# Engine orders, PSUM banks and the first transfers of a two-block attention kernel arranged anew

**Trace summary.** The page is one execution under the profiler, slowest core; times in us unless marked ns, Lnnn a source line. Parts: engine busy times, 40 slices in busy tenths (PEclk is TensorE's granted clock), DMA queues, the critical chain, the costliest instruction groups (busy, mean ns, idle before and its releaser), DMA issues.

```text
span 93.8 us, 2121 instructions; the slowest of 8 cores (91.5 to 93.8 us)
## 1 busy us (share of the span) xinstructions
PE 79.0 (84%) x901; PEld 58.2 (62%) x901; DVE 56.0 (60%) x132; ACT 39.8 (42%) x64; POOL 21.4 (23%) x37
## 2 busy tenths in 40 slices
PE   4997988736899999999999899299977899999900
PEld 1355655424686868686877686176654699999600
DVE  1003699998017596708598796699698951144070
ACT  6002021114895622387956133860894334544100
POOL 6800000733000052800000301850003307302030
PEclk9999999999999999999999999966999999999997
DMA  2789899789992000000000000000000000000101
GB/s 62 257 155 360 285 328 263 169 201 352 322 342 105 3 0 3 7 0 0 0 7 0 0 7 0 0 3 0 0 7 0 0 0 0 7 0 0 56 0 56
DMA packets 2889, 7.88 MB, mean 84 GB/s; under 512 B 704, under 2 KB 960, under 8 KB 2496
## 3 DMA queue, kind: packets, MB, share of 16 engines
q1 hardware_dynamic: 2880, 7.75, 27.4%
HBM read 7.48 MB, written 0.26 MB: 83 GB/s over the span
## 4 chain that ended last, share of the span: by engine, by line
PE 46%; DVE 26%; issue 8%; DMA 7%; POOL 4%; ACT 3%; SPq 1%; POOLq 1%; DVEq 0%
PE ps L243 44%; DVE rneg L739 9%; DMA qk<-in_qk 7%; POOL rstd L1097 4%; DVE xn L794 3%; DVE stats L785 2%; DVE negpad L748 2%; ACT probs L573 2%; PE ps L246 2%; DVE acc L760 1%; SPq L234 1%; DVE y L779 1%; DVE mv L788 1%; DVE context L768 1%; DVE ctxT L774 1%
## 5 line engine op out<-in xcount | busy, mean ns | idle before, releaser
L573 ACT ACTIVATE probs<-ps 128x1024 f32<-128x1024 f32 x24 | 23.3, 1028 | 10.7 <-PE ps L243 10.6
L1097 POOL TENSOR_TENSOR rstd<-vare,neg_half 128x1 f32<-128x1 f32 x8 | 5.4, 675 | 51.6 <-DVE vare L791 51.6
L757 DVE TENSOR_SCALAR probs<-probs 128x1024 f32<-128x1024 f32 x16 | 11.7, 743 | 0.5 <-ACT probs L573 0.5
L739 DVE TENSOR_REDUCE rneg<-ps 128x4 f32<-128x1024 f32 x8 | 9.3, 1217 | 0.5 <-PE ps L243 0.5
L760 DVE STREAM_TRANSPOSE acc<-ps 128x256 f32<-128x256 f32 x12 | 5.3, 438 | 6.5 <-PE ps L243 6.4
L243 PEld LDWEIGHTS ps<-ca_normT,w 128*128 128x128 f32 x64 | 8.3, 191 | 0.6 <-issue 0.2
L602 ACT ACTIVATE hidden<-ps,cols 128x128 f32<-128x128 f32 x16 | 5.5, 366 | 7.0 <-PE ps L243 6.8
L243 PE MATMUL ps<-ca_normT,w 128*128 128x128 f32 x64 | 8.5, 276 | 0.0
L243 PE MATMUL ps<-w,hidden 128*128 128x256 f32 x32 | 8.4, 380 | 0.0
L243 PE MATMUL ps<-probs,ca_v_ones 128*32 128x128 f32 x128 | 5.5, 313 | 0.6 <-DVE acc L760 0.6
L243 PEld LDWEIGHTS ps<-w,hidden 128*128 128x128 f32 x32 | 5.5, 191 | 0.4
(11 more groups left out here) (93 smaller groups left out, 131.5 us busy)
## 6 DMA issues: line engine op xcount, KB each, us to landing
w<-in_L_xattn_w SPq DMA_DIRECT2D x2, 1024.0 KB, 19.0
rows<-in_rows SPq DMA_DIRECT2D x1, 1152.0 KB, 14.1
sa_in<-in_sa_in SPq DMA_DIRECT2D x1, 768.0 KB, 8.9
ca_kv<-in_ca_kv SPq DMA_DIRECT2D x1, 512.0 KB, 9.4
xq<-in_xq SPq DMA_DIRECT2D x1, 384.0 KB, 3.0
ck<-in_ck SPq DMA_DIRECT2D x1, 384.0 KB, 5.9
qk<-in_qk SPq DMA_DIRECT2D x1, 256.0 KB, 6.7
l_wv<-in_L_xattn_Wv SPq DMA_DIRECT2D x1, 256.0 KB, 8.4
```

Source lines behind the costliest of these rows:

```text
L573: nc.scalar.activation(probs[2 * t + kt][:, 2 * p:2 * p + 2, :], ps[:, at:at + 2, :], ACT.Exp, scale=SCALE).then_inc(*ph.exp_done.next(t, ...
L739: nc.vector.tensor_reduce(rneg[:, t, half, 2 * p:2 * p + 2, :], ps[:, at:at + 2, :].rearrange("p j (e n) -> p j e n", e=EO), AX.X, ALU.max ...
L757: nc.vector.tensor_scalar(at, at, CLIP_LO, CLIP_HI, ALU.max, ALU.min).then_inc(*ph.clip_done.next(t, kt, p))
L1097: nc.gpsimd.tensor_tensor(rstd[:, t:t + 1], vare[:, t:t + 1], neg_half[:, t:t + 1], ALU.pow).then_inc(*rstd_done.next(t))
```

**Starting point.**

- measured, median of 3 runs: 97.89 us (95.54 to 98.92)
- profiled execution, its own time: 95.58 us
- its span, slowest core: 93.8 us (the cores: 91.5 to 93.8)
- PE, DVE, ACT, POOL busy: 79.0, 56.0, 39.8, 21.4 us
- chain that ended last: PE 46%, DVE 26%, issue 8%, DMA 7%, POOL 4%, ACT 3%
- one issue on the load queue in that chain: 0.37 to 0.43 us
- PE busy from 8.8 to 25 us (l0's maxima): 12.76 of 16.2 us
- PE busy from 25 to 39 us, from 39 to 54 us: 13.40 of 14.0, 14.52 of 15.0 us
- PE busy from 54 to 61 us, from 61 to 74 us: 5.30 of 7.0, 11.22 of 13.0 us
- granted TensorE clock: 1.00 but for 0.87 (61 to 74 us) and 0.97 (from 74 us)

**Task.**

```python
# x, ctx: (8, 256, 256) f32; 16 heads of 16; weights 256x256, w1 256x1024, w2 1024x256
def _L0_xattn_ref(v, k, q, ...):
    V, K, Q = split_heads(v @ Wv + bv), split_heads(k @ Wk + bk), split_heads(q @ Wq + bq)
    attn = jax.nn.softmax(einsum('bhqd,bhkd->bhqk', Q, K) / sqrt(d), axis=-1)
    out = merge(attn @ V) @ Wo + bo + q
    return gamma * (out - mu) * rsqrt(var + EPS) + beta
...
def _L1_xattn_ref(main_seq, condition_seq, mask, ...):
    # masked_softmax: e = exp(clip(scores, -50, 50)), masked rows zero, e / sum(e)
    a = mha(main_seq, main_seq, main_seq, sa_wq, sa_wk, sa_wv, sa_wo, mask)
    x = layer_norm(main_seq + a, g1, be1)
    a = mha(x, condition_seq, condition_seq, ca_wq, ca_wk, ca_wv, ca_wo, None)
    x = layer_norm(x + a, g2, be2)
    ff = gelu(x @ w1 + b1, approximate=False) @ w2 + b2
    return layer_norm(x + ff, g3, be3)
...
x = _L0_xattn_ref(ctx_1024, ctx_1024, x, ...)
x = _L1_xattn_ref(x, ctx_1024, mask_BxS_bf1, ...)
```

**Modification.** The arithmetic is the same. Three things are arranged anew: the bank table, the order of the instructions on TensorE, ScalarE, VectorE and GpSimd with the waits that go with it, and the load list, in which `first_cols` travels inside `xq0` and `cols` and `keep` inside `wo_l0`, and `ca_kv` goes behind `sa_in`. The nine matmuls on zeros at the start stay; none are put elsewhere.

```diff
-    "l0": {"q": (0, 3), "k": (1, 7), "v": (2, 6), "turn": (2, 3),
-           "max": {(0, 0): (4, 2), (0, 1): (6, 0), (1, 0): (4, 0), (1, 1): (6, 4)},
...
+    "l0": {"q": (0, 6), "k": (1, 7), "v": (2, 2), "turn": (3, 0),
+           "max": {(0, 0): (0, 2), (0, 1): (0, 4), (1, 0): (4, 6), (1, 1): (6, 0)},
+           "scores": {(0, 0): (4, 6), (0, 1): (2, 0), (1, 0): (0, 6), (1, 1): (2, 6)}, "acc": ((5, 1), (3, 2)),
...
-        loads = [("xq0", xq0[:], a["xq0"]), ("first_cols", first_cols[:], a["first_cols"]), ("ck0", ck0[:], a["ck0"]),
-                 ("qk1", qk1[:], a["qk1"]), ("wv_l0", w["l0"]["v"][:], a["L0_xattn_Wv"]),
+        loads = [("xq0", xq0_pack[:], a["xq0"]), ("ck0", ck0[:], a["ck0"]), ("qk1", qk1[:], a["qk1"]),
+                 ("wv_l0", w["l0"]["v"][:], a["L0_xattn_Wv"]),
                  ("first_rows", first_rows[:], a["first_rows"].to_broadcast((P, len(FIRST_ROWS), D))),
-                 ("ca_kv", ca_kv[:], a["ca_kv"]), ("x_rows", x_rows[:], a["x_rows"]),
-                 ("wo_l0", w["l0"]["o"][:], a["L0_xattn_Wo"]), ("cols", cols[:], a["cols"]),
-                 ("keep", keep_u8[:], a["keep"]), ("sa_in", sa_in[:], a["sa_in"]),
-                 ("rows", rows[:], a["rows"].to_broadcast((P, len(ROW_VECTORS), D))),
+                 ("x_rows", x_rows[:], a["x_rows"]), ("wo_l0", wo_pack[:], a["wo_l0"]), ("sa_in", sa_in[:], a["sa_in"]),
+                 ("ca_kv", ca_kv[:], a["ca_kv"]), ("rows", rows[:], a["rows"].to_broadcast((P, len(ROW_VECTORS), D))),
...
 # TensorE, l0's maxima and first scores
-            max_scores(1, 0)
+            max_scores(0, 0)
             project_half(l0, "k", 1)
-            pe.wait_ge(*l0.max_done.at(1, 0, 0))
-            max_scores(0, 0)
+            pe.wait_ge(*l0.max_done.at(0, 0, 0))
             pe.wait_ge(*l0.k_out.at(1))
-            pe.wait_ge(*l0.max_done.at(1, 0, 1))
             max_scores(0, 1)
             pe.wait_ge(loaded["wv_l0"], 16)
             pe.wait_ge(*l0.max_done.at(0, 0, 1))
             project_v(l0, 0)
             pe.wait_ge(*l0.max_done.at(0, 1, 0))
+            max_scores(1, 1)
+            pe.wait_ge(*l0.v_out.at(0))
             project_v(l0, 1)
-            pe.wait_ge(*l0.max_done.at(0, 0, 0))
-            pe.wait_ge(*l0.v_out.at(1))
-            max_scores(1, 1)
             pe.wait_ge(ident_ready, 1)
             pe.wait_ge(*l0.neg_low.at(0))
             turn_neg(0)
+            pe.wait_ge(*l0.max_done.at(1, 1, 0))
+            max_scores(1, 0)
+            pe.wait_ge(*l0.negT_out.at(0))
             pe.wait_ge(*l0.max_done.at(1, 1, 1))
+            scores(l0, 0, 1)
+            subtract_max(0, 1)
+            pe.wait_ge(*l0.max_done.at(1, 0, 1))
             scores(l0, 0, 0)
-            pe.wait_ge(*l0.negT_out.at(0))
             subtract_max(0, 0)
+            pe.wait_ge(*l0.exp_done.at(0, 1, 1))
             pe.wait_ge(*l0.neg_low.at(1))
             turn_neg(1)
...
 # TensorE, ff
+            pe.wait_ge(*gelu_done.at(1, 1))
+            up(1, 2)
+            down(1, 0)
+            pe.wait_ge(*ff_y.at(0))
             up(1, 3)
             pe.wait_ge(*gelu_done.at(1, 2))
...
 # VectorE, l0's maxima
-            row_max(1, 0, 0)
-            dve.wait_ge(*l0.max_full[1].at(1, 0))
-            row_max(1, 0, 1)
+            row_max(0, 0, 0)
             dve.wait_ge(*l0.max_full[1].at(0, 0))
             row_max(0, 0, 1)
             dve.wait_ge(*l0.max_full[0].at(0, 1))
             row_max(0, 1, 0)
-            row_max(0, 0, 0)
             dve.wait_ge(*l0.max_full[1].at(0, 1))
             row_max(0, 1, 1)
...
             neg_low_half(0)
+            dve.wait_ge(*l0.max_full[0].at(1, 1))
+            row_max(1, 1, 0)
             dve.wait_ge(*l0.max_full[1].at(1, 1))
             row_max(1, 1, 1)
-            row_max(1, 1, 0)
-            dve.wait_ge(*l0.max_done.at(1, 1, 0))
+            dve.wait_ge(*l0.max_full[0].at(1, 0))
+            row_max(1, 0, 0)
+            dve.wait_ge(*l0.max_full[1].at(1, 0))
+            row_max(1, 0, 1)
+            dve.wait_ge(*l0.max_done.at(1, 0, 1))
             neg_high_half(1)
...
 # VectorE, behind sa's first root
             add_eps(0, sa.eps, sa.var_done)
-            dve.wait_ge(*sa.exp_done.at(1, 1, 0))
-            clip(sa, 1, 1, 0)
+            dve.wait_ge(*sa.av_full.at(1, 1, 0))
+            turn_acc(sa, 1, 0)
+            dve.wait_ge(*sa.acc_turned.at(1, 0))
+            denominators(sa, 1, 0)
             dve.wait_ge(*sa.rstd_done.at(0))
             norm_rows(sa, 0)
...
 # GpSimd
-            pool.wait_ge(*l0.v_out.at(0))
-            add_bv(0)
             pool.wait_ge(*l0.v_out.at(1))
             add_bv(1)
             pool.wait_ge(loaded["x_rows"], 16)
+            pool.wait_ge(*l0.neg_low.at(0))
             first_residual()
+            add_bv(0)
...
             scale_rows(l0, 0)
+            pool.wait_ge(*l0.xg_done.at(0))
+            shift_rows(l0, 0)
             pool.wait_ge(*l0.var_done.at(1))
             root(1, l0.rstd_done)
-            pool.wait_ge(*l0.xg_done.at(0))
-            shift_rows(l0, 0)
...
             root(0, sa.rstd_done)
+            pool.wait_ge(*sa.xn_done.at(0))
+            scale_rows(sa, 0)
+            pool.wait_ge(*sa.xg_done.at(0))
+            shift_rows(sa, 0)
             pool.wait_ge(*sa.var_done.at(1))
             root(1, sa.rstd_done)
-            scale_rows(sa, 0)
             pool.wait_ge(*sa.xn_done.at(1))
             scale_rows(sa, 1)
-            pool.wait_ge(*sa.xg_done.at(1))
-            shift_rows(sa, 1)
-            shift_rows(sa, 0)
```

More of the change, by code:

```diff
@@ L39 @@
          "ca": ("L1_xattn_g2", "L1_xattn_be2")}
+COLUMNS = (len(COLS) - 1) * KT + FT
 BANKS = {
-    "l0": {"q": (0, 3), "k": (1, 7), "v": (2, 6), "turn": (2, 3),
-           "max": {(0, 0): (4, 2), (0, 1): (6, 0), (1, 0): (4, 0), (1, 1): (6, 4)},
[L45 to L53, removed]
+    "l0": {"q": (0, 6), "k": (1, 7), "v": (2, 2), "turn": (3, 0),
+           "max": {(0, 0): (0, 2), (0, 1): (0, 4), (1, 0): (4, 6), (1, 1): (6, 0)},
+           "scores": {(0, 0): (4, 6), (0, 1): (2, 0), (1, 0): (0, 6), (1, 1): (2, 6)}, "acc": ((5, 1), (3, 2)),
+           "out": (2, 2), "xnT": ((1, 7), (3, 0))},
+    "sa": {"q": (1, 1), "k": (0, 0), "v": (2, 0),
+           "scores": {(0, 0): (4, 6), (0, 1): (2, 4), (1, 0): (6, 2), (1, 1): (0, 6)}, "acc": ((0, 5), (4, 2)),
+           "out": (5, 0), "xnT": ((0, 1), (2, 3))},
+    "ca": {"q": (3, 2), "k": (6, 0), "v": (3, 0),
+           "scores": {(0, 0): (2, 4), (0, 1): (0, 6), (1, 0): (0, 4), (1, 1): (0, 2)}, "acc": ((6, 3), (7, 6)),
+           "out": (7, 7), "xnT": ((3, 1), (6, 0))},
+    "ff": {"up": {(t, f): bank for t, banks in enumerate(((6, 4, 5, 0, 7, 0, 4, 5), (3, 0, 0, 1, 0, 3, 4, 3)))
                    for f, bank in enumerate(banks)},
-           "down": (5, 2)},
+           "down": (1, 2)},
 }
@@ L365, in _ @@
             turn_neg(0)
+            pe.wait_ge(*l0.max_done.at(1, 1, 0))
+            max_scores(1, 0)
+            pe.wait_ge(*l0.negT_out.at(0))
             pe.wait_ge(*l0.max_done.at(1, 1, 1))
+            scores(l0, 0, 1)
+            subtract_max(0, 1)
+            pe.wait_ge(*l0.max_done.at(1, 0, 1))
             scores(l0, 0, 0)
[L368 removed]
             subtract_max(0, 0)
+            pe.wait_ge(*l0.exp_done.at(0, 1, 1))
             pe.wait_ge(*l0.neg_low.at(1))
             turn_neg(1)
[L372 to L374 removed]
+            pe.wait_ge(*l0.bv_added.at(1))
+            attend(l0, 0, 1, 1, first=True)
             pe.wait_ge(*l0.exp_done.at(0, 0, 1))
             scores(l0, 1, 1)
+            pe.wait_ge(*l0.negT_out.at(1))
             subtract_max(1, 1)
[L378 to L383, removed]
[L384 to L385 removed]
+            pe.wait_ge(*l0.bv_added.at(0))
+            attend(l0, 0, 0, 1)
+            pe.wait_ge(*l0.exp_done.at(0, 0, 0))
+            attend(l0, 0, 0, 0, first=True)
+            attend(l0, 0, 1, 0)
+            pe.wait_ge(*l0.acc_turned.at(0, 1))
+            pe.wait_ge(*l0.exp_done.at(1, 1, 1))
             scores(l0, 1, 0)
@@ L388, in _ @@
             pe.wait_ge(loaded["wo_l0"], 16)
+            pe.wait_ge(*l0.exp_done.at(1, 1, 0))
+            pe.wait_ge(*l0.ctxT_out.at(0, 1))
+            project_out(l0, 0, 1, first=True)
             pe.wait_ge(*l0.ctxT_out.at(0, 0))
-            project_out(l0, 0, 0, first=True)
-            pe.wait_ge(*l0.ctxT_out.at(0, 1))
-            project_out(l0, 0, 1)
+            project_out(l0, 0, 0)
             attend(l0, 1, 1, 0, first=True)
@@ L416, in _ @@
             turn_norm(l0, 1)
-            pe.wait_ge(*sa.q_out.at(0))
             scores(sa, 0, 0)
@@ L441, in _ @@
             scores(sa, 1, 1)
-            pe.wait_ge(*sa.exp_done.at(1, 0, 1))
-            project_half(ca, "k", 0)
+            pe.wait_ge(*sa.clip_done.at(1, 0, 0))
+            attend(sa, 1, 0, 0, first=True)
             pe.wait_ge(loaded["wo_sa"], 16)
@@ L466, in _ @@
             project_tile(ca, "q", 0)
+            pe.wait_ge(*sa.ctxT_out.at(1, 0))
```

(152 more changed lines are left out.)

297 lines of the change are left out of this document (139 added, 158 removed).

**Effect.** The edit saved 4.6% of the run time.

The changed kernel took 90.85 us (median of four, 90.72 to 91.32) against 96.72 us of the kernel before on the same chip (median of four, 95.10 to 98.92). The ratio is 0.954 with a 95% interval of 0.947 to 0.961, so it is faster by 4.6%, where 1.9% was forecast.

A forecast was written before the change was run, and what follows sets the result against it. TensorE was taken to bound most of the kernel. Terms of 0.4 + 0.8 + 0.5 - 0.2 = 1.5 us off the 97.89 us median gave 96.4, placed a little lower at 96.0 us; range 93.6 to 98.4 us.

The forecast's parts named there:

- l0's maxima: In l0, first scores wait behind six row maxima, not seven, tile 0's negatives behind four, not six: 0.8 us gained.
- the layer norms: Around the norms, two roots and two `norm_rows` cleared of work beside them: about 1.6 us on the chain, 0.5 us counted.
- discount: Around the norms, TensorE has other work meanwhile or finds the next wait, so about 1.6 us counts as 0.5 us.
- the clock: New bank table couples TensorE to gelu, residual and clip; waits open gaps, granted clock falls longer: 100 us; slower given 0.12.
- The start: At the start, one small transfer less ahead of the second half weights takes one issue away: about 0.4 us gained.
- The price of the cast: In l0, the cast took 1.31 us beside GpSimd's late additions, which move away; counted inside the 0.8 us for the maxima.
- The feed-forward phase: TensorE's 14.93 us of work stays; a new wait for the first residual before up(1, 3) may cost 0.2 us.

**Why the prediction was wrong.**

The forecast was 96.0 us, 1.9% faster, with a range down to 93.6; the kernel took 90.85 us, ratio 0.954. The direction was right, and the size was too small by more than half, because two terms of the sum were undersized (l0's maxima, and the layer norms by their discount) and a third, the clock, was not in the sum at all.

**The main cause.** GpSimd's elementwise instructions no longer lie beside VectorE instructions that work in SBUF. With nothing but GpSimd's instructions moved (and the waits that go with it), the old kernel came down from 78.67 to 76.61 us between its first row maximum and its last output rows. The changed kernel needs 75.94 there. So the moves give 2.06 of the 2.73 us, and in time a ratio of 0.961 (0.942 to 0.980), where the whole change gave 0.954. This is their worth in the old kernel. In the changed one GpSimd's order in l0 and sa, put back, costs only 0.6 us, and its addition behind the negatives was not put back. Three meetings made up the 2.06 us: the cast of tile 0's negatives in l0, 1.30 us beside a GpSimd addition of 1.26 us and 0.18 us without; `norm_rows` of tile 1 in l0 and in sa, 0.81 and 0.41 us; ca's first two clips, 2.38 us together beside two additions and 1.28 us without.

The starts show how they wait. On core 5 of the kernel before, GpSimd's addition and VectorE's cast:

```profile
17.36 1.26 POOL L1091 TENSOR_TENSOR resid_l<-x_rows,first_rows 128x512 f32<-128x512 f32 x1
```

```profile
17.37 1.29 DVE L748 CAST negpad<-rneg 128x16 fp32r<-128x16 f32 x1
```

The addition ended at 18.62 us, the cast at 18.66. So the cast stood until the other was through; had it only run slower, the two would not have to end together. The Trainium skill, page "SBUF — State Buffer", section "Who interferes with whom", says that VectorE in a mode that uses both port pairs and GpSimd exclude each other for a whole instruction, and that whichever issues first blocks the other; the trace agrees, with the cast ending 0.04 us after the addition. The row maxima, which read PSUM, took 1.21 to 1.23 us each with GpSimd beside them or not.

**The start: 0.4 us forecast.** The half weights landed 0.5 us earlier on the slowest cores (8.26 for 8.77 us), the first row maximum started on average 0.38 us earlier and on the slowest core 0.50 us. This term held, by the traces alone: the packing was not tried by itself. Over all profiled kernels, the first row maximum started at 10.66 us on average with the old load list (40 cores of five kernels) and at 10.01 with the new one (20 cores of three), on different chips.

**l0's maxima: 0.8 us forecast, 1.39 measured.** Two causes were put into one number. The GpSimd addition moved behind the negatives is worth 0.83 us by itself (78.67 to 77.84 us). The new order of the maxima is worth 0.56 us: with the old order put back in the changed kernel, it needs 76.49 us instead of 75.93. The traces have the same sum: on core 5 the first residual comes 19.82 us behind the first row maximum before and 18.43 after. The price of the cast was in the forecast, but it was not carried through as a term of its own.

**Layer norms: 1.6 us counted as touched, 0.5 taken.** GpSimd's new order in l0 and sa alone is worth 1.23 us on the kernel before (77.44 us). The step that failed is the discount "TensorE has other work to do meanwhile", for `norm_rows`: tile 1's norm in l0 and sa is what TensorE waits for. L0's gave its 0.4 us in full (0.38 at sa's first residual), and with sa's shortened, TensorE's gap ahead of the turned norm went from 1.06 to 0.67 us. For the roots the discount held: sa's and ca's first roots fell from 0.93 to 0.55 and 0.63 us in the changed kernel, with the other engines' new orders, and all that is not GpSimd's place or the maxima leaves 0.1 us. The forecast also missed that the burst of two multiplications and two additions reached past the norms into ca's first clips, 1.1 us longer for the two. With the new VectorE order the same burst costs only 0.6 us (76.53 for 75.93), as ca's first clips then take 0.68 to 0.88 us beside it; the effects of the two orders do not simply add.

**The feed-forward phase: 0.2 us lost forecast.** Nothing was lost: from its first matmul to the second tile's last residual it took 14.98 us before and 14.62 after on core 5, and some of that is a projection that now comes ahead of it.

**The clock: forecast only as a way to 100 us.** It went the other way. In the profiled execution before, three of eight cores fell from 2.4 to 1.2 GHz for 3 to 7 us, two behind a gap of 1.14 us in TensorE's work at 18 us and one behind a gap of 1.06 us at 58 us, and lost 2.1, 2.1 and 0.9 us. As the metric is the slowest core, one such core sets the time. The changed kernel has neither gap at that length (0.99 and 0.67 us are its longest there), and none of its cores fell. In the traces of all kernels, cores fell in 7 of 36 cases behind one of these two gaps, and in none of 84 where it was shorter or filled. By the mean clock of the cores over all executions, the kernel before has such a stretch on 51 of 118 cores, the same kernel with both gaps filled by matmuls on zeros on 1 of 30, and the changed kernel on none of 32. So what TensorE does in these gaps matters, though filling them also moved the clips. It is not the whole condition. With GpSimd's order put back, the changed kernel has the gap of 1.06 us again and no such core in 28; the kernel before with GpSimd's instructions moved has gaps of only 0.70 and 0.67 us and two in 32. What else decides stays open. The falls go with the spread: 95.10 to 98.92 us before, 90.72 to 91.32 after. The forecast took 97.89 us, the median at hand, for its base; a part of it was this loss.

Summed on the slowest cores of the two profiled executions: 0.50 us at the start, 2.06 from GpSimd's place, 0.56 from the order of the maxima, about 0.1 from all other orders and banks together, 0.94 from the clock and 0.50 from a chance meeting of GpSimd and VectorE on that core, which is 4.7 us of span. The 2.06 us were measured on the kernel before and the 0.56 on the changed one, so the 0.1 is only what they leave, and another order of undoing the parts would split the 2.73 us otherwise; no single bank was tried.

**What to carry to other kernels.**

When VectorE and GpSimd both work in SBUF, look in the two timelines for pairs that start together: the instruction that is several times its own usual length (0.18 and 1.30 us here) is standing. A wait that moves the uncritical GpSimd instruction behind it can be a cheap gain: one wait gave 0.83 us here. Price such a meeting in full wherever the next engine has a gap right behind it; a discount needs a row that shows other work there. Read the granted clock core by core before taking a median as a base: a gap in TensorE's work can cost twice, once as a wait and once as a stretch at half clock on some cores, and the slowest core pays it. Compare the mean clock of all executions before calling a gap harmless or guilty: eight cores of one trace are few.

**What the runs showed of the hardware that was not expected.**

- A gap of only 1.1 us in TensorE's work was followed by a stretch of 3 to 7 us at 1.2 GHz on some cores and not on others with the same gap at the same place (4 of 16 at one, 3 of 20 at the other). No gap of 0.99 us or less at these two places was followed by one, in 84 cases. But one of the kernels with the gap of 1.06 us had no such core in 28 over all its executions, where another had 9 in 32; in the first the idle time behind the next matmuls was 0.19 us, in the second 0.64. Whether that is the reason was not tried.
- It works both ways between VectorE and GpSimd: sa's first root, a power of one column, took 0.93 us beside a clip of 0.68 us and 0.55 us beside a transpose out of PSUM. And in the changed kernel two such places are left on core 5. At each a GpSimd multiplication of 1.11 us (0.73 elsewhere) begins within a clip of 0.69 us, and the next VectorE instruction in SBUF is long in turn: a `normalise` of 0.83 us (0.25 to 0.29 elsewhere) at the first, a clip of 0.82 at the second. The first, VectorE, then GpSimd:

```profile
49.55 0.69 DVE L758 TENSOR_SCALAR probs<-probs 128x1024 f32<-128x1024 f32 x1
50.15 0.83 DVE L769 TENSOR_TENSOR context<-acc,rden 128x128 f32<-128x128 f32 x1
```

```profile
49.71 1.11 POOL L1106 TENSOR_TENSOR xg<-xn,rows 128x256 f32<-128x256 f32 x1 [0.53 <-DVE xn L795]
```

- The first row maximum starts up to 1.5 us apart on the cores of most executions (9.94 to 11.44 us with GpSimd's new order alone on the kernel before) and 2.6 us apart on the full-clock cores of one (9.77 to 12.34 us, with only the wait for the negatives added), as the first transfers land. Behind it most full-clock cores agree within 0.1 us over 76 us, all eight of the changed kernel within 0.03 us. Differences of about 0.1 us between two schedules could therefore be read here from one profile, although the times of the kernel before scatter by 4%.
